# V weights loaded ahead of six ctx tiles, with ctx transposes placed between the V projections

**Trace summary.** How to read it: one execution, slowest core, us unless ns; L and a number is a source line. 1 busy time by engine, 2 the same in 40 slices (tenths; PEclk the granted TensorE clock), 3 DMA queues, 4 the chain that set the end, 5 groups by cost and what they waited for, 6 DMA issues and landing times.

```text
span 600.0 us, 9386 instructions
## 1 busy us (share of the span) xinstructions
PE 567.5 (95%) x2978; PEld 470.2 (78%) x2978; DVE 483.9 (81%) x843; ACT 299.5 (50%) x611; POOL 253.1 (42%) x207
## 2 busy tenths in 40 slices
PE   6989999999959999999999999999999999999793
PEld 5977888887747888888788888888888888888682
DVE  5888777858688879797887979879797887979954
ACT  4453243344476456645735754563674565465512
POOL 0353514115347338515634841652483176144113
PEclk9999999999978999999999999999999999999998
DMA  8951515074702090164219017232811912340003
GB/s 301 338 165 48 159 37 175 28 202 79 202 1 106 2 209 36 70 107 102 105 24 185 35 70 130 80 105 48 161 54 51 155 55 105 70 70 0 2 1 140
DMA packets 65803, 60.17 MB, mean 100 GB/s; under 512 B 6836, under 2 KB 52148, under 8 KB 65784
## 3 DMA queue, kind: packets, MB, share of 16 engines
q1 hardware_dynamic: 65784, 59.93, 38.8%
HBM read 45.76 MB, written 10.49 MB: 94 GB/s over the span
## 4 chain that ended last, share of the span: by engine, by line
PE 62%; DVE 17%; issue 11%; ACT 4%; POOL 4%; DMA 0%; POOLq 0%; DVEq 0%; SPq 0%; ACTq 0%
PE bank L462 18%; PE bank L463 17%; PE bank L464 17%; PE bank L649 4%; PE bank L666 3%; DVE xacc L1047 2%; ACT rope_tmp L787 2%; DVE mid_lo L1047 2%; PE bank L468 1%; DVE rope_tmp L1047 1%; PE bank L732 1%; DVE q_mem L1047 1%; DVE pT_second L1047 1%; DVE turned L1047 1%; DVE bank L1047 1%
## 5 line engine op out<-in xcount | busy, mean ns | idle before, releaser
L787 ACT ACTIVATE rope_tmp<-bank 64x512 f32<-64x512 f32 x160 | 95.0, 594 | 126.1 <-PE bank L464 95.5
L1610 POOL TENSOR_TENSOR rope_tmp<-rope_tmp,sinT 128x512 f32<-128x512 f32 x64 | 82.1, 1291 | 115.8 <-ACT rope_tmp L787 115.8
L462 PE MATMUL bank<-wide_hi,mid_hi 128*128 128x512 f32 x320 | 125.1, 391 | 2.1 <-DVE rope_tmp L1047 1.6
L463 PE MATMUL bank<-wide_lo,mid_hi 128*128 128x512 f32 x320 | 124.6, 389 | 0.0
L464 PE MATMUL bank<-wide_hi,mid_lo 128*128 128x512 f32 x320 | 124.5, 389 | 0.0
L462 PE MATMUL bank<-xnT_hi,wide_hi 128*128 128x512 f32 x256 | 102.2, 399 | 0.3 <-POOL wide_lo L1550 0.3
L463 PE MATMUL bank<-xnT_lo,wide_hi 128*128 128x512 f32 x256 | 100.1, 391 | 0.0
L464 PE MATMUL bank<-xnT_hi,wide_lo 128*128 128x512 f32 x256 | 99.7, 390 | 0.0
L1550 POOL TENSOR_TENSOR wide_lo<-raw,wide_hi 128x512 fp32r<-128x512 f32 x64 | 85.2, 1365 | 33.4 <-ACT wide_hi L787 33.4
L1047 DVE TENSOR_TENSOR rope_tmp<-bank,cosT 128x512 f32<-128x512 f32 x80 | 55.1, 688 | 49.6 <-ACT rope_tmp L787 49.3
L462 PEld LDWEIGHTS bank<-wide_hi,mid_hi 128*128 128x128 f32 x320 | 60.1, 188 | 15.6 <-DVE rope_tmp L1047 2.2
(11 more groups left out here) (137 smaller groups left out, 946.3 us busy)
## 6 DMA issues: line engine op xcount, KB each, us to landing
late<-v_scratch SPq DMA_DIRECT2D x64, 256.0 KB, 6.4
raw<-in_L_xattn_Wq SPq DMA_DIRECT2D x8, 1024.0 KB, 9.4
raw<-in_L_xattn_Wo SPq DMA_DIRECT2D x8, 1024.0 KB, 5.0
v_scratch<-turned SPq DMA_DIRECT2D x16, 256.0 KB, 2.6
v_scratch<-pT_second SPq DMA_DIRECT2D x16, 256.0 KB, 3.0
k_rot<-k_rot SPq DMA_DIRECT2D x7, 512.0 KB, 3.0
raw<-in_ctx SPq DMA_DIRECT2D x8, 256.0 KB, 4.0
q_mem<-in_L_xattn_Wv SPq DMA_DIRECT2D x4, 512.0 KB, 5.9
```

The costliest lines, as they stand in the source:

```text
L462: pe.matmul(dst, lhs[0], rhs[0], start=first, stop=False)
L463: pe.matmul(dst, lhs[0], rhs[1], start=False, stop=False)
L787: return act.activation(dst, src, ACT.Copy)
L1610: pool.tensor_tensor(swapped[:, b, :], swapped[:, b, :], sinT[:, t * UTOK:(t + 1) * UTOK], ALU.mult).then_inc(rope_sin, 1)
```

**Starting point.**

| | before |
| --- | --- |
| time, median of 3 runs | 604.24 us |
| profiled execution, its own time | 601.8 us |
| its span | 600.0 us |
| TensorE (PE) matmuls busy | 567.5 us, 95% |
| VectorE (DVE) busy | 483.9 us, 81% |
| ScalarE (ACT) busy | 299.5 us, 50% |
| GpSimd (POOL) busy | 253.1 us, 42% |

**Task.**

```python
x = x + _L0_attn_ref(_layernorm(x), mask, weight, bias)
x = x + _L0_xattn_ref(_layernorm(x), ctx, ctx, pos, smask, Wq, Wk, Wv, Wo)
x = x + _L0_ffn_ref(_layernorm(x), A, B, Wr)
...
# in _L0_xattn_ref
k = (key @ Wk).reshape(nb, q_len, KVH, D).transpose(0, 2, 1, 3)
v = (value @ Wv).reshape(nb, q_len, KVH, D).transpose(0, 2, 1, 3)
cos = cos_t[position_ids][:, None]
sin = sin_t[position_ids][:, None]
```

**Patch.** The load of the first V weights moves from behind the eighth ctx tile to behind the second. ScalarE and VectorE split these weights after ctx tile 1 instead of after ctx tile 7. TensorE turns tiles 0 to 3, runs V projection 0, turns tiles 4 and 5, runs projection 1, turns tiles 6 and 7 and runs projection 2. Projection v of the first pair waits for `tr_dve` of at least 2v + 2, in place of one wait for all eight tiles. VectorE reads the positions before ctx tiles 6 and 7, and writes the low part of V projection 0 after them.

```diff
--- before.py
+++ after.py
@@ -343,9 +343,11 @@
                 sp.dma_start(wo_raw, wo[bass.ds(g * HW, HW), :].rearrange("(h d) n -> d h n", d=P)).then_inc(d_wo, 16)
 
             sp.dma_start(ident, consts[:, C_IDENT:C_BLOCKS]).then_inc(d_ident, 16)
-            for n in range(TILES):
+            load_ctx(0)
+            load_ctx(1)
+            load_pair(wv_raw, wv, 0, d_wv)
+            for n in range(2, TILES):
                 load_ctx(n)
-            load_pair(wv_raw, wv, 0, d_wv)
             sp.dma_start(pos_i, pos_row.unsqueeze(0).broadcast_to([P, TOK])).then_inc(d_pos, 16)
             sp.dma_start(con[:, C_BLOCKS:C_END], consts[:, C_BLOCKS:C_END]).then_inc(d_con, 16)
             sp.dma_start(table, consts[:, C_END:C_ALL]).then_inc(d_con, 16)
@@ -471,6 +473,8 @@
             def project_v(p, v, tiles=(0, 1), first=False):
                 if 0 in tiles and (not isinstance(p, int) or 4 * p + v >= 2):
                     pe.wait_ge(v_dve, 4 * p + v - 1)
+                if isinstance(p, int) and p == 0 and 0 in tiles:
+                    pe.wait_ge(tr_dve, 2 * v + 2)
                 for j in tiles:
                     tile = 2 * v + j
                     tok = slice(tile * P, (tile + 1) * P)
@@ -499,11 +503,14 @@
                                       start=(c == 0 and part is table_hi), stop=(c == MAX_POS // P - 1 and part is table_lo))
                 m.then_inc(qk_filled, 1)
 
-            for n in range(TILES):
+            for n in range(4):
                 transpose_ctx(n)
-            pe.wait_ge(tr_dve, TILES)
             project_v(0, 0, first=True)
+            transpose_ctx(4)
+            transpose_ctx(5)
             project_v(0, 1)
+            transpose_ctx(6)
+            transpose_ctx(7)
             project_v(0, 2)
             pe.wait_ge(table_split, 1)
             rope_table(0)
@@ -817,12 +824,16 @@
                 copy(cosT[0:HALF, tok], QK[t][0:HALF, :])
                 copy(cosT[HALF:P, tok], QK[t][0:HALF, :]).then_inc(qk_act, 1)
 
-            for n in range(TILES):
-                ctx_hi(n)
+            ctx_hi(0)
+            ctx_hi(1)
             act.wait_ge(d_wv, 16)
             for c in range(CH):
                 copy(wv_hi[:, c, :], wv_raw[:, c, :]).then_inc(wv0_hi_done, 1)
+            for n in range(2, 6):
+                ctx_hi(n)
             v_hi_part(0, 0)
+            ctx_hi(6)
+            ctx_hi(7)
             act.wait_ge(d_con, 32)
             copy(table_hi, table).then_inc(table_hi_done, 1)
             v_hi_part(0, 1)
@@ -1110,16 +1121,20 @@
                 lo_part(tok_tile(ctxT_lo, n), bank_chunks(CTX_T[n]), tok_tile(ctxT_hi, n)).then_inc(tr_dve, 1)
 
             dve.memset(minus_half[:, :], -0.5).then_inc(const_set, 1)
-            for n in range(TILES):
-                ctx_lo(n)
+            ctx_lo(0)
+            ctx_lo(1)
             for c in range(CH):
                 dve.wait_ge(wv0_hi_done, c + 1)
                 lo_part(wv_lo[:, c, :], wv_raw[:, c, :], wv_hi[:, c, :]).then_inc(wv0_split, 1)
+            for n in range(2, 6):
+                ctx_lo(n)
 
             dve.wait_ge(d_pos, 16)
             dve.tensor_scalar(pos_f, pos_i, 0.0, float(MAX_POS), ALU.is_lt, ALU.mult).then_inc(pos_step, 1)
             dve.wait_ge(pos_step, 1)
             tt(pos_f, pos_f, pos_i, ALU.add).then_inc(pos_step, 1)
+            ctx_lo(6)
+            ctx_lo(7)
             v_lo_part(0, 0)
             dve.wait_ge(d_con, 32)
             dve.wait_ge(pos_step, 2)
```

**Effect.** Slower: a run takes 1.4% more time than it did.

The changed kernel takes 612.48 us (611.43 to 612.95, 4 runs) against 604.18 us of the kernel before in the same job (603.97 to 604.31, 4 runs). The ratio is 1.0142, 95% interval 1.0119 to 1.0165. The forecast was 606.1 us, range 604.8 to 607.3: the direction held, the size did not.

What follows compares the result with a forecast made beforehand. Up to about 25 us the kernel was taken as a relay between input transfers, TensorE, ScalarE and VectorE. The 3.4 us earlier first projection isn't kept; the table product's 1.9 us delay carries to the end: 606.1 us, range 604.8 to 607.3.

Steps and rivals of the forecast that it cites:

- the direction: Whole kernel: slower, at 606.1 us; chances slower 0.78, within 0.2% 0.15, faster 0.07.
- the prediction's path: Up to about 25 us: VectorE's later V low part delays third projection, one-hots and table product, despite the earlier first projection.
- the first projection: TensorE's first V projection: starts near 8.6 instead of 12.00 us, takes 2.9 us; the 3.4 us gain isn't kept.
- the one-hots: VectorE behind the V low part: eight one-hots and the table's low part take 3.8 us as before, ending near 22.4.
- the table product: TensorE's rotary table product: waits for one-hots and the table's low part, starts near 22.6 us, about 1.9 us late.
- The forecast of +1.9 us for the order: VectorE handles ctx tiles 6 and 7 before the first V low part; the table product starts about 1.9 us late.
- the delay is carried to the end: After the table product: later work follows from it, TensorE's longest later wait absorbs nothing, so +1.9 us stays.

**Why the direction held and the size did not.**

**Main cause.** The change made the kernel 8.3 us slower. In the profiled executions 7.9 us of delay stand at the small block matmul behind the table product (32.31 against 24.37 us). The main cause is that VectorE, in its new order, lets TensorE wait ahead of the third projection and of that product, and longer than predicted, because its one-hots now run beside GpSimd's split of the K weights, which delayed them by 2.1 us. With that split held back until the table is split and VectorE's order mended, the kernel took 605.88 us, and its ratio to the kernel before was 1.0034 instead of 1.0142: an estimated 6.5 us of the loss was gone. No other single repair gave back as much as holding back the split: ratio 1.0068, about 4.5 us (0.74% of 604; the two intervals allow about 2 to 7). The traces show 3.1 us of it: the block matmul came 2.7 us earlier although ctx tile 4 was turned 0.4 us later. The idle time also brought TensorE's clock down under the product (1.7 us, a part of the 6.5). Apart from this the first projection began late and ran at half pace (2.6 us). So the prediction's path was right, and three terms of its sum were too small: the first projection, the one-hots and the table product.

**The direction and the order: right.** The prediction said that the earlier first projection would not pay, since VectorE handles ctx tiles 6 and 7 ahead of the V low part, which holds up the third projection and the one-hots. TensorE did wait 2.17 us ahead of that projection, and 0.29 us once VectorE took the low part first. The forecast of +1.9 us for the order also fits: with GpSimd held back in both runs, mending this order brought the end of the V low part from 21.39 to 18.36 us. 1.14 us of these 3.03 are no gain, as ctx tile 4 was turned that much earlier in this execution (13.34 instead of 14.48 us). That leaves 1.9 us.

**The first projection: mis-sized by 2.6 us.** The prediction let it run from 8.6 for 2.9 us, to 11.5. It ran from 9.26 to 14.10 us. It began late since the transposes behind the wait for tile 2 took 1.97 us for eight, 0.25 us each, where eight take 1.03 us at full pace; its own matmuls were 0.21 us apart up to 13.46 us, and 0.12 from there. 256 columns in 0.213 us are 1.2 GHz; in 0.12 us they are 2.1 GHz, which only the level of 2.4 GHz allows. The Trainium skill, "TensorE: Matmul & The Clock Gate", section "What's actually happening", says it in one sentence: "the default state is throttled, and activity releases the throttle." The traces agree on the start: in each of them the first transposes are 0.21 us apart, and the pace doubles later. In the kernel before, where TensorE turned all ctx tiles without a long wait, full pace came at 7.3 us; in the five profiled executions with an idle time of 1.6 to 3.0 us ahead of ctx tile 2 and no spare work in it, between 11.4 and 13.6 us. With eight spare transposes in that gap, and nothing else changed, it came at 7.3 us, the projection took 3.0 us and the kernel 609.90 us (ratio 1.0108). But with the same spare transposes, the split held back and VectorE's order mended it came at 12.6 us, so the gap is one reason for the late full pace, and what else decides it is not shown.

**The one-hots: mis-sized by 2.1 us.** The prediction carried their 3.8 us over from the trace of before. They and the table's low part took 5.9 us, 20.99 to 26.90, as one of them lasted 2.62 us beside a GpSimd operation of 2.45 us. With that operation held back the pair took 0.88 us. In the kernel before the same GpSimd operation began at 19.65 us, when the last one-hot had just been written (19.15 + 0.48), so the two had missed each other by a hair. The Trainium skill, "SBUF — State Buffer", section "Who interferes with whom", has the rule: a VectorE `tensor_scalar` in a two-port mode and a GpSimd operation exclude each other, and whoever starts first holds the shared ports for the whole instruction. This agrees with the trace: the one-hot, a `tensor_scalar`, ended just behind the split (24.3 against 24.04 us), and a reduction beside the same split took the 2.27 us that it always takes. The clue stood in the trace of the kernel before, in the view of the line that applies the layer norm (count: shortest/median/longest in ns):

```profile
L1082 DVE TENSOR_SCALAR raw<-xacc,mean_var,rstd x6: 545/548/2481, 31.8 to 54.9; 128x512 f32<-128x512 f32 x6
```

The one of 2.5 us runs beside a GpSimd split of 2.36 us that starts at 32.27.

**The table product: mis-sized by 1.7 us.** The prediction counted it with 3.7 us. It took 5.35 us, since the granted clock was 0.53 from 27 to 30 us, mostly the level of 1.2 GHz, behind TensorE's 2.17 and 2.78 us of idle time. With spare matmuls in these two gaps the clock stayed at 1.00, the product took 3.8 us and the kernel 609.42 us (ratio 1.0110).

**The sum.** Every term is the difference of two single executions. 1.9 (predicted) + 2.6 (first projection) - 0.2 (the steps between it and the V low part) + 2.1 (one-hots) + 1.7 (clock) makes 8.1, against 7.94 us read at the block matmul. That the delay is carried to the end was right as well: it was still 7.88 us at the first score matmuls.

**What stays open.** With the split held back and VectorE's order mended, 2.0 us remain (ratio 1.0034, interval 1.0009 to 1.0059). With only the load of the V weights moved behind the second ctx tile, and the order of the engines as before, the kernel lost 2.4 us (606.36 us, ratio 1.0050); its trace shows TensorE idle twice for 2.2 us ahead of the first projection and half pace behind that. Whether the same is all of the rest here was not tried apart. With spare transposes added the kernel took 604.86 us, no different from the kernel before, but in its trace the first projection still had half pace up to 12.65 us, so this last step is not explained by it. Nor is it shown how much the later falls of the clock, which change from execution to execution, add to the 8.3 us.

**What to carry to other kernels.**

When an order changes, durations read from the old trace hold only where the neighbours stay the same. Look for each moved VectorE operation what GpSimd will do at its new time, and look in the old trace for one instance of the same form that is far longer than the median. Price idle time of TensorE twice: the wait, and the slower work behind it; an earlier start that breaks up its first work can give back all that it gains.

**What the runs showed of the hardware beyond expectation.**

- The granted clock in the profile did not show the slow start. In the changed kernel it reads 1.00 from 8 to 13.5 us, while the matmuls there are 0.21 us apart. The trace has no record of the clock ahead of 13.54 us, and a stretch without a record is counted as 1.00; the first record, to full, stands where the pace goes to 0.12 us (in the kernel before, at 7.26 us). The pace of the matmuls is the surer sign at the start.
- Where the clock falls decides which work pays. With GpSimd held back the third projection paid (4.2 instead of 2.9 us) and the table product hardly (3.9); in the changed kernel it was the reverse (2.9 and 5.35).
- Moving 512 KB ahead of ctx tile 2 kept TensorE waiting for that tile by 1.6 to 3.0 us in five profiled executions without spare work in that gap. The first loads were queued in the same order in all five.
